# Paged attention with adapters: the order of semaphore waits, waits of the mask left out, four places for the row maxima

### What is the reference?

```python
q = _rope(_rmsnorm(einsum(x, Wq), q_norm_w), pos)      # 32 heads of 128
k = _rope(_rmsnorm(einsum(x, Wk), k_norm_w), pos)      # 8 heads of 128
v = einsum(x, Wv)
k_all = concat([k_cache[block_table], k]); v_all = concat([v_cache[block_table], v])
valid = concat([arange(512) < cache_seqlens, ones(32)])
scores = where(valid, einsum(q, k_all) * SCALE, -1e30)
o = einsum(softmax(scores), v_all)
x = x + einsum(o, Wo)
x = x + (x @ base_weight.T + base_bias + lora1(x)); x = x + 2 * lora2(x); x = x + base3(x) + 2 * lora3(x)
```

### What does the change do?

In the attention stage the order of the waits changes in six places. Of the five waits of `mask_scores` the one for the scores stays in every unit and the one for the mask stays once per sequence, ahead of it; those on `probs_ready`, `probs_turned` and `new_gathered` are gone; the row maxima have four places in place of two.

```diff
--- before.py
+++ after.py
@@ -615,7 +615,7 @@
         seqlen_now = sb("seqlen_now", [P, 2])
         vrow = early.vrow
         vrow_now = sb("vrow_now", [P, 2, GATHERS], I32)
-        nmax = sb("nmax", [P, 2])
+        nmax = sb("nmax", [P, RING])
         probs = sb("probs", [P, SLOTS, KEYS])
         probs_new = sb("probs_new", [P, 2, HALF_HEADS, SEQ])
         sums = sb("sums", [P, SLOTS])
@@ -814,19 +814,19 @@
                    .then_inc(kq_hi_ready, 1)
 
             def exponentials(i, n):
-                u, par = PAIR * i + n, n % 2
-                act.wait_ge(scores_masked, u + 1)
+                u = PAIR * i + n
                 if n % HALF_HEADS == 0:
                     wait(act, rsum_ready, (PAIR // HALF_HEADS) * i + n // HALF_HEADS - 1)
-                act.activation(probs[:, n % SLOTS, :], probs[:, n % SLOTS, :], ACT.Exp, bias=nmax[:, par:par + 1],
+                act.wait_ge(scores_masked, u + 1)
+                act.activation(probs[:, n % SLOTS, :], probs[:, n % SLOTS, :], ACT.Exp, bias=nmax[:, n % RING:n % RING + 1],
                                scale=-1.0, accum_out=sums[:, n % SLOTS:n % SLOTS + 1]).then_inc(probs_ready, 1)
 
             def turned_out(i, n):
                 u, par = PAIR * i + n, n % 2
-                act.wait_ge(probs_turned, u + 1)
                 wait(act, pv_done, u - 1)
                 if n % HK == (BY_VECTOR + 1) % HK:
                     wait(act, probsT_ready, u)
+                act.wait_ge(probs_turned, u + 1)
                 act.copy(probsT[:, par, :, :].rearrange("k j q -> k (j q)"), ps[:, turn_bank(n), :])\
                    .then_inc(probsT_ready, 1)
 
@@ -857,15 +857,14 @@
                                   ALU.subtract).then_inc(kq_lo_ready, 1)
 
             def mask_scores(i, n):
-                u, par = PAIR * i + n, n % 2
-
-                wait_all(dve, dve_passed, (qk_done, u + 1), (mask_ready, 2 * i + n // HK + 1),
-                         (probs_ready, u - 1), (probs_turned, u - SLOTS + 1),
-                         (new_gathered, (PAIR // HALF_HEADS) * i + n // HALF_HEADS - 1))
+                u = PAIR * i + n
+                if n % HK == 0:
+                    dve.wait_ge(mask_ready, 2 * i + n // HK + 1)
+                wait_all(dve, dve_passed, (qk_done, u + 1))
                 dve.tensor_tensor_reduce(probs[:, n % SLOTS, :].rearrange("q (a k) -> q a k", a=2),
                                          ps[:, 0:2, 0:HALF_KEYS],
                                          mask[:, (n // HK) % 2, :].rearrange("q (a k) -> q a k", a=2),
-                                         1.0, 0.0 + 3e38, ALU.add, ALU.min, nmax[:, par:par + 1])\
+                                         1.0, 0.0 + 3e38, ALU.add, ALU.min, nmax[:, n % RING:n % RING + 1])\
                    .then_inc(scores_masked, 1)
 
             def invert_sums(i, n):
@@ -878,25 +877,25 @@
             def turned_out(i, n):
 
                 u, par = PAIR * i + n, n % 2
-                dve.wait_ge(probs_turned, u + 1)
                 wait(dve, pv_done, u - 1)
                 dve.wait_ge(probsT_ready, u)
+                dve.wait_ge(probs_turned, u + 1)
                 dve.tensor_copy(probsT[:, par, :, :].rearrange("k j q -> k (j q)"), ps[:, turn_bank(n), :])\
                    .then_inc(probsT_ready, 1)
 
             def new_turned_out(i, n):
 
                 group, g_par = (PAIR // HALF_HEADS) * i + n // HALF_HEADS, (n // HALF_HEADS) % 2
+                wait(dve, seq_done, 2 * i + n // HK)
                 dve.wait_ge(new_turned, group + 1)
-                wait(dve, seq_done, 2 * i + n // HK)
                 dve.tensor_copy(probsT_new[:, g_par, :], ps[:, NEW_BANK, 0:P]).then_inc(probsT_new_ready, 1)
 
             def normalize(i, n, side):
 
                 b, places = 2 * i + n // HK, slice(2 * side, 2 * side + 2)
-                dve.wait_ge(seq_done, b + 1)
                 dve.wait_ge(rsum_ready, HALVES * (b + 1))
                 wait(dve, oT_ready, HALVES * b)
+                dve.wait_ge(seq_done, b + 1)
                 dve.tensor_tensor(o_out[:, :, places, :].rearrange("q f h d -> q h f d"),
                                   ps[:, OUT_BANK + 2 * side:OUT_BANK + 2 * side + 2, 0:HALVES * D]
                                   .rearrange("q h (f d) -> q h f d", f=HALVES),
@@ -956,10 +955,10 @@
 
             def turn_probs(i, n):
                 u = PAIR * i + n
-                pe.wait_ge(probs_ready, u + 1)
                 wait(pe, probsT_ready, u - 1)
                 if turn_bank(n) == NEW_BANK:
                     wait(pe, probsT_new_ready, (PAIR // HALF_HEADS) * i + n // HALF_HEADS)
+                pe.wait_ge(probs_ready, u + 1)
                 for j in range(GATHERS):
                     last = pe.transpose(ps[:, turn_bank(n), P * j:P * j + P], probs[:, n % SLOTS, P * j:P * j + P],
                                         ident[:, :])
```

### Where does the old version spend its time?

How to read it: one execution, slowest core, us unless ns; L and a number is a source line. 1 busy time by engine, 2 the same in 40 slices (tenths; PEclk the granted TensorE clock), 3 DMA queues, 4 the chain that set the end, 5 groups by cost and what they waited for, 6 DMA issues and landing times. The chain is left out here.

```text
span 2337.1 us, 53149 instructions
## 1 busy us (share of the span) xinstructions
PE 2280.3 (98%) x15334; PEld 2021.8 (87%) x15334; DVE 1641.4 (70%) x2913; ACT 1567.2 (67%) x4297; POOL 921.0 (39%) x947
## 2 busy tenths in 40 slices
PE   9999999998998999999999999999978999999998
PEld 7888888888998999999999999999975777777776
DVE  6799999955887888888888888888866222222222
ACT  4888888856887888888888888888864222222222
POOL 1233333313443444444444444444414444444443
PEclk9999999999999999999999999999989999999999
DMA  5344434448997998889988899989957333333331
GB/s 203 89 137 136 129 110 129 122 141 278 350 337 260 305 307 287 302 295 307 301 301 293 295 307 302 301 297 293 307 181 222 95 98 100 94 98 100 94 97 61
DMA packets 422575, 494.27 MB, mean 211 GB/s; under 512 B 39605, under 2 KB 343269, under 8 KB 420072
## 3 DMA queue, kind: packets, MB, share of 16 engines
q1 hardware_dynamic: 376744, 346.16, 45.9%
q0 software_dynamic: 45760, 147.31, 19.1%
HBM read 289.90 MB, written 88.08 MB: 162 GB/s over the span
## 5 line engine op out<-in xcount | busy, mean ns | idle before, releaser
L985 PE MATMUL banks<-a_v,a_probsT 128*128 128x128 f32 x4096 | 544.7, 276 | 12.7 <-ACT a_probsT L830 8.5
L985 PEld LDWEIGHTS banks<-a_v,a_probsT 128*128 128x128 f32 x4096 | 500.6, 193 | 13.5 <-ACT a_probsT L830 9.0
L865 DVE CUSTOM_DVE_ANT_0 a_probs<-banks,a_mask 128x544 f32<-128x544 f32 x512 | 371.1, 725 | 148.6 <-PE banks L954 101.3
L821 ACT ACTIVATE a_probs<-a_probs,a_nmax 128x544 f32<-128x544 f32 x512 | 384.8, 752 | 62.9 <-DVE a_nmax L865 59.7
L952 PE MATMUL banks<-a_kqhi 128*128 128x272 f32 x1024 | 337.0, 329 | 5.1 <-DVE a_nmax L865 0.9
L830 ACT COPY a_probsT<-banks 128x512 f32<-128x512 f32 x448 | 262.2, 585 | 112.7 <-PE banks L964 84.1
L762 POOL DMA_INDIRECT a_v<-in_v_rows,a_vrow_now x248 | 293.9, 1185 | 98.1 <-issue 98.1
L1196 POOL DMA_INDIRECT f_down<-in_down,f_down_now x192 | 216.5, 1127 | 244.7 <-PE banks L1377 194.8
L964 PE MATMUL banks<-e_ident,a_probs 128*128 128x128 f32 x2048 | 307.5, 273 | 0.0
L544 PE MATMUL banks<-p_wh,p_xh 128*128 128x512 f32 x768 | 299.1, 390 | 2.5 <-DVE p_wl L410 1.9
L544 PE MATMUL banks<-p_wh,p_xl 128*128 128x512 f32 x768 | 298.8, 389 | 0.0
(11 more groups left out here) (131 smaller groups left out, 4483.4 us busy)
## 6 DMA issues: line engine op xcount, KB each, us to landing
a_kqraw<-a_kcache SPq DMA_DIRECT2D x448, 128.0 KB
e_first_keys<-a_kcache SPq DMA_DIRECT2D x432, 128.0 KB
q_scratch<-p_xstage SPq DMA_DIRECT2D x128, 256.0 KB, 2.8
o_scratch<-e_vout SPq DMA_DIRECT2D x128, 256.0 KB, 3.8
f_o_raw<-o_scratch SPq DMA_DIRECT2D x128, 256.0 KB, 2.9
e_first_keys<-q_scratch SPq DMA_DIRECT2D x32, 512.0 KB
a_kqraw<-q_scratch SPq DMA_DIRECT2D x32, 512.0 KB
p_wraw<-in_w_all SPq DMA_DIRECT2D x11, 1024.0 KB, 5.5
```

The lines of the kernel that those rows point to most:

```text
L821: act.activation(probs[:, n % SLOTS, :], probs[:, n % SLOTS, :], ACT.Exp, bias=nmax[:, par:par + 1], scale=-1.0, accum_out=sums[:, n % SLO ...
L865: dve.tensor_tensor_reduce(probs[:, n % SLOTS, :].rearrange("q (a k) -> q a k", a=2), ps[:, 0:2, 0:HALF_KEYS], mask[:, (n // HK) % 2, :].r ...
L985: last = pe.matmul(ps[:, OUT_BANK + n % HALF_HEADS, out_cols(half)], probsT[:, par, j, :], v[:, b_par, j, D * (n % HK):D * (n % HK) + D], ...
```

### What were the times without the change?

| what | value |
|---|---|
| time, median of 3 runs | 2333.44 us (2327.34 to 2337.19) |
| the profiled execution | 2338.92 us |
| its span | 2337.1 us |
| PE busy | 2280.3 us (98%) |
| DVE busy | 1641.4 us (70%) |
| ACT busy | 1567.2 us (67%) |
| POOL busy | 921.0 us (39%) |
| granted TensorE clock, mean | 0.993 |

### What did the forecast say?

The prediction took the loop through VectorE's mask and banks 0 and 1 to bound attention. Winning 0.08 us a unit over 512 units, 41 us, gave 2333 - 41 = 2292 us, 8 times in 10 between 2262 and 2322.

### Faster or slower?

New time over old: 0.9889, so faster.

| | kernel before | kernel after |
|---|---|---|
| median | 2335.32 us (4 runs, 2327.34 to 2341.36) | 2310.09 us (4 runs, 2304.2 to 2311.04) |
| profiled execution, span | 2338.92 us, 2337.1 us | span 2309.2 us |
| first to last score weight load of attention | 535.2 to 1726.6 us: 1191.4 us | 535.7 to 1698.4 us: 1162.7 us |

The ratio of the times is 0.9889 (95% interval 0.9854 to 0.9924): 1.1% faster, 26 us by the ratio and 25.2 us between the medians, with an interval clear of 1. The spans differ by 27.9 us and the attention stages by 28.7 us, so the gain lies in attention. The kernels of the experiments ran beside further runs of the kernel before (medians 2333.57 and 2335.06 us).

A forecast was written before the change was run, and what follows sets the result against it.

The forecast's parts named there:

- The loop through banks 0 and 1 times attention: Attention: the next scores need banks 0 and 1 read by VectorE's mask; this loop, not full TensorE, sets the time.
- Met waits behind the scores' wait cost: VectorE's mask: four met waits stand behind the scores' wait; removing them takes about 0.2 us off each waiting mask's start.
- 0.11 us of gap, of which 0.08 us per unit over 512 units: TensorE weight loads before the scores: 0.11 us lost per unit, 56 us in all; 0.08 us winnable, 41 us.
- A part lost to VectorE's other work: Attention: a 0.7 us normalization, transpose or copy ahead of a mask makes it late, leaving 0.08 of 0.11 us.
- The reordered waits elsewhere and the fourth place for the maxima: Waits reordered outside the mask, and four places for the row maxima: taken as worth nothing.
- Transfers as the way to a slower kernel: Attention, DMA share 0.90: earlier key and value requests collide and stall it, about 2345 us; slower given 0.05.

The follow-up runs named there:

- nine waits: Kernel before with four more waits, the same four once more and met long before, written behind the mask's wait for the scores: 2369.19 us, ratio 1.0147.

### Why was the prediction right in direction and too large in size?

The change was forecast to save 41 us and give 2292 us, between 2262 and 2322. It saved 25 to 26 us and gave 2310.1 us.

**The main cause.** Each score matmul group needs two PSUM banks that VectorE's mask of the unit before must have read. VectorE starts the mask once its wait for the scores is met and the instructions behind that wait are worked through, about 0.09 us for each. In the kernel before, the compiled program had one to four such instructions at 7 of the 16 places of the loop, which is unrolled over 16 units; the change left none. The mean from the scores' end to the mask fell from 0.305 to 0.204 us, the gap in TensorE's weight loads ahead of the scores from 0.091 to 0.010 us, and the kernel from 2335.3 to 2310.1 us, a ratio of 0.9889 (0.9854 to 0.9924). It is shown from four sides. The old waits put back in the new kernel: 2333.5 us, all the gain lost. The mask's waits changed alone: 2303.7 us, all of it there. All five waits kept and only the scores' forced to the end by a step between: 2307.9 us, all of it there. One instruction that waits for nothing put behind that wait in the new kernel: 2329.6 us, three quarters lost.

**The loop through banks 0 and 1 times attention, though TensorE looks 99.6% busy.** Right in the steady stretches. The modelled ends of the matmuls covered the gaps; the gap seen in the weight loads was real and closed. In the trace before, the score load follows the mask's end by 0.13 us in 81% of the units.

**Met waits behind the scores' wait cost, 0.2 us per mask that waits.** Right in kind, about twice too large in size, and it failed as a reading of the source. The price came from one unit, whose mask started 0.31 us after its scores, against 0.04 us for ScalarE's copy. The floor of a mask is 0.19 us, not 0.04, since even the new kernel has it; so 0.12 us of that unit could go. And of the four waits that the source writes behind, something stood behind in 7 places of 16 only: in the other nine the compiler had already put the scores' wait into the last instruction, and the latency fell from 0.23 to 0.19 us. Over all, 0.10 us went.

**0.11 us of gap, of which 0.08 us per unit over 512 units, 41 us.** This is the term of the sum that was mis-sized. The 0.11 us came from one unit; the mean gap was 0.091 us. Of it 0.081 us closed, but only in seven units of eight: in the eighth the new values' matmuls stand ahead of the scores. That makes 0.070 us per unit, as the 64-unit period shows (147.0 to 142.5 us), and 36 us in 512. That 0.081 us comes so near the forecast 0.08 is luck: the forecast came there from too large a gap, less a loss that the traces do not show (next step).

The attention stage gained 28.7 us, or 0.056 us per unit. The other 7 us lie where ScalarE waits for keys to land. In both kernels the keys of unit 72 came as late, and ScalarE went on at 714.0 and 713.9 us. Of the kernel before:

```profile
713.97 0.75 ACT L813 CAST a_kqhi<-a_kqraw 128x672 fp32r<-128x672 f32 x1 [9.25 <-DMA a_kqraw<-a_kcache]
```

and of the kernel after, with a second such wait that the kernel before does not have:

```profile
713.89 0.75 ACT L813 CAST a_kqhi<-a_kqraw 128x672 fp32r<-128x672 f32 x1 [10.29 <-DMA a_kqraw<-a_kcache]
...
1287.90 0.75 ACT L813 CAST a_kqhi<-a_kqraw 128x672 fp32r<-128x672 f32 x1 [2.64 <-DMA a_kqraw<-a_kcache]
```

So what the first 72 units had saved, 72 x 0.070 = 5 us, was waited away, and the 64 units around 1288 us took 144.5 us in place of 142.5. Together that is the 7 us. Where the mask's waits alone were changed, the first of these waits ended at 702.7 us, and the stage took 1155.1 us, 36 us less than before, though three shorter ones followed. No run took the transfers away, so these 7 us are read from traces and not shown by an experiment.

**A part lost to VectorE's other work.** Not seen in the traces. Behind a normalization or an output transpose of 0.7 us the mask of the new kernel starts 0.18 to 0.20 us after its scores, at times just as the engine comes free, and the score load finds no gap. The one place with a later mask (0.31 us) also stands behind a normalization, but that had ended 0.4 us before the mask started, so it is not what delayed it. VectorE had the room: 701 of 800 us busy.

**The reordered waits elsewhere and the fourth place for the maxima are worth nothing.** Right: with these alone the ratio is 0.9985 (0.9964 to 1.0005).

**Transfers as the way to a slower kernel.** The kernel did not become slower, but this is where part of the gain went. The DMA share rose from 0.90 to 0.92, and waits for transfers grew. From the waits view of 535 to 1735 us, of the kernel before:

```profile
ACT a_kqhi L813 <- DMA a_kqraw<-a_kcache: 9.3, 1, 9.3
...
DVE e_vout L911 <- DMA o_scratch<-e_vout: 0.8, 1, 0.8
```

and of the kernel after:

```profile
ACT a_kqhi L813 <- DMA a_kqraw<-a_kcache: 12.9, 2, 10.3
...
DVE e_vout L910 <- DMA o_scratch<-e_vout: 6.5, 2, 6.3
```

The two rows do not add up to time lost: VectorE's wait of 6.3 us ran at the same time as ScalarE's of 10.3.

### What carries over to other kernels?

Put the wait that is met last into the last instruction ahead of the operation, and look in the compiled program whether it stayed there: the written order is not kept, and a step of its own between the early waits and the late one held it. Met waits ahead of the late one, or in one instruction with it, were free here even at eight of them (0.23 us with five waits and with nine); one instruction behind it, waiting or not, delayed the operation by about 0.09 us. Where matmuls look full, judge gaps by the weight loads, and by how constant the distance is from the releaser's end to the start; a latency that differs by place in an unrolled loop points first at the instructions between and not at the engines, though one late place here (0.31 us, with nothing between) stays unexplained.

### What was not expected of the hardware?

- Behind a met wait VectorE took 0.09 us for each instruction that does no work on data, register arithmetic, a wait already met and an empty step alike (0.32 us with one, 0.76 us with six). In the traces such instructions start 0.07 to 0.10 us apart. The Trainium skill, Advanced Engine Details and Errata, § Network/Comms, gives 50 to 100 ns for reading a semaphore from a sequencer; the 0.09 us here lies in that range, but the empty step, which reads none, cost as much (0.19 to 0.28 us).
- The Trainium skill, VectorE: DVE Perf Modes, § Rules for kernel authors, advises for chained VectorE operations to minimize operations and not semaphores. Here, where VectorE waits for TensorE, the traces bear that out for waits ahead of the late one (0.23 us with five and with nine waits); for what stands behind it the measurement decides, and it cost up to 0.57 us a mask (0.76 against 0.19).
- Two waits in one instruction are not quite alike in order: with the scores' wait first in the pair the latency was 0.23 us, with it second or alone 0.18 to 0.20 us. No run isolates this.
